# A graph network's node steps skewed deeper, attention's merges spread out, and first indices loaded ahead of table and constants

**Trace summary.** How to read it: one execution, slowest core, us unless ns; L and a number is a source line. 1 busy time by engine, 2 the same in 40 slices (tenths; PEclk the granted TensorE clock), 3 DMA queues, 4 the chain that set the end, 5 groups by cost and what they waited for, 6 DMA issues and landing times. The chain is left out here.

```text
span 10508.3 us, 186491 instructions
## 1 busy us (share of the span) xinstructions
PE 6738.4 (64%) x44080; PEld 5814.6 (55%) x44080; DVE 5113.5 (49%) x10177; ACT 3432.7 (33%) x11766; POOL 7513.8 (72%) x6864
## 2 busy tenths in 40 slices
PE   1355555555554699999996577777775455555553
PEld 1244444444442488888883477777773255555553
DVE  3344444444444533333334677878785533333333
ACT  0122222222221244444442355555552133333333
POOL 5688888888886577777772577777772277777776
PEclk6677777777776899999997899999997677777776
DMA  6444444444446644444443466666663222222222
GB/s 191 73 54 54 54 54 54 54 52 54 54 54 134 194 132 131 132 135 132 133 132 107 134 180 177 180 179 180 180 179 92 94 80 80 80 80 80 80 80 80
DMA packets 1050246, 1150.33 MB, mean 109 GB/s; under 512 B 309721, under 2 KB 788124, under 8 KB 1049856
## 3 DMA queue, kind: packets, MB, share of 16 engines
q0 software_dynamic: 429632, 591.51, 28.9%
q1 hardware_dynamic: 568870, 531.76, 16.7%
q10 hardware_dynamic: 51648, 25.96, 0.9%
HBM read 820.56 MB, written 328.04 MB: 109 GB/s over the span
## 5 line engine op out<-in xcount | busy, mean ns | idle before, releaser
L436 POOL DMA_INDIRECT acc<-edge_sums,edge_ix x1568 | 2421.9, 1545 | 535.0 <-issue 290.7
L803 POOL DMA_INDIRECT edge_rows<-kv,edge_ix x1568 | 1534.5, 979 | 526.4 <-issue 452.2
L803 POOL DMA_INDIRECT edge_rows<-a,edge_ix x1568 | 1483.1, 946 | 510.0 <-issue 464.2
L803 POOL DMA_INDIRECT edge_rows<-types,edge_ix x1568 | 1483.0, 946 | 502.9 <-issue 471.1
L476 PE MATMUL edge_sum_psum<-edge_weighted,edge_equal 128*128 128x128 f32 x3136 | 512.5, 316 | 1362.8 <-ACT edge_weighted L492 1362.8
L476 PEld LDWEIGHTS edge_sum_psum<-edge_weighted,edge_equal 128*128 128x128 f32 x3136 | 465.4, 228 | 1378.2 <-issue 1378.2
L947 DVE TENSOR_TENSOR edge_spread<-edge_rel,edge_place_psum 128x512 f32<-128x512 bf16 x784 | 503.6, 684 | 1230.4 <-PE edge_msg_psum L891 1221.6
L465 PE MATMUL edge_row_psum<-edge_tab,edge_spread 128*128 x6272 | 920.8, 307 | 0.0
L465 PEld LDWEIGHTS edge_row_psum<-edge_tab,edge_spread 128*128 128x128 f32 x6272 | 843.2, 216 | 109.2 <-issue 109.2
L888 PEld LDWEIGHTS edge_msg_psum<-rows_tab,edge_spread 128*128 128x128 f32 x6272 | 777.7, 195 | 193.5 <-issue 193.5
L1017 PE MATMUL edge_in_psum<-keep_ident,edge_rows 128*128 128x128 f32 x1568 | 332.2, 348 | 853.6 <-DMA edge_rows<-types,edge_ix 851.6
(11 more groups left out here) (184 smaller groups left out, 13455.2 us busy)
## 6 DMA issues: line engine op xcount, KB each, us to landing
edge_rel<-rel SPq DMA_DIRECT2D x196, 512.0 KB
hot<-edge_hot SPq DMA_DIRECT2D x392, 256.0 KB
edge_hot<-hot SPq DMA_DIRECT2D x392, 256.0 KB
edge_rel<-rel SPq DMA_DIRECT2D x392, 128.0 KB
edge_far<-far SPq DMA_DIRECT2D x98, 512.0 KB
acc<-pro_zero ACTq DMA_DIRECT2D x56, 448.0 KB
acc<-edge_sums,edge_ix POOLq DMA_INDIRECT x1568
node_in<-acc SPq DMA_DIRECT2D x56, 448.0 KB
```

The costliest lines, as they stand in the source:

```text
L436: pool.indirect_dma_start(out=t[f"acc{e % ACCS}"][:, :], out_offset=bass.IndirectOffsetOnAxis(ap=ix[:, h, e:e + 1], axis=0), in_=sums[:, h ...
L803: pool.indirect_dma_start(out=self.rows[:, h, e, :], out_offset=None, in_=table[:, :], in_offset=bass.IndirectOffsetOnAxis(ap=self.ix[:, h ...
```

**Starting point.**

| what | value |
|---|---|
| time, median of 3 runs (lowest to highest) | 10494.84 us (10492.33 to 10508.22) |
| the profiled execution's own time, its span | 10510.06 us, 10508.3 us |
| PE (TensorE) busy | 6738.4 us (64%) |
| DVE (VectorE) busy | 5113.5 us (49%) |
| ACT (ScalarE) busy | 3432.7 us (33%) |
| POOL (GpSimd) busy | 7513.8 us (72%) |
| gathers of attention (POOL, L803 from `kv`), 1568 of them | busy 1534.5 us, 979 ns each, idle before them 526.4 us, of which issue 452.2 us |
| mean granted clock of TensorE | 0.821 |

**Reference program.**

```python
# layer 1: a weighted sum of projected rows
x = layernorm(x + segment_sum(edge_weight * (x @ W.T + b)[dst], src))
# layer 2: a message per edge, summed by dst, then an update
m = relu(concat(x[src], x[dst], edge_weight1) @ W_msg + b_msg)
x = layernorm(x + x @ W_res + relu(concat(x, segment_sum(m, dst)) @ W_upd + b_upd))
# layer 3: attention with 4 heads of 32, softmax over the edges of a dst
q, k, v = x @ Wq + bq, x @ Wk + bk, x @ Wv + bv
w = segment_softmax(sum_head(q[dst] * k[src]) / sqrt(32), dst)
x = layernorm(x + segment_sum(v[src] * w, dst) + x @ Wr + br)
# layer 4: one of 4 linear maps by edge type, maximum by dst
x = layernorm(x + x @ W[4] + bias[4] + segment_max((x @ W[type] + bias[type])[src], dst))
```

**Change tried.** The diff, cut to its core. In `node_phase` the work on a step's statistics, its scaling and its transposed copy become stages of their own, with buffers for two steps, and run one step further ahead. In `edges_sum1` and `edges_max3` the first index loads are issued ahead of the constants and the table, and the sums' buffer is cleared after the first indices are computed. In `edges_attend2` ScalarE's `widen` stands ahead of `collect`, and VectorE's four merges of a quad stand between its other operations, at the head of its order, where they stood together near the end.

```diff
--- before.py
+++ after.py
@@ -571,8 +571,8 @@
...
-        stats, mv = m.sb("stats", [P, STEP, 6]), m.sb("mv", [P, STEP, 2])
-        dev, inv, shift = m.sb("dev", [P, STEP]), m.sb("inv", [P, STEP]), m.sb("shift", [P, STEP])
+        stats, mv = m.sb("stats", [P, STEP, 6]), m.sb("mv", [P, 2, STEP, 2])
+        dev, inv, shift = (m.sb(x, [P, 2, STEP]) for x in ("dev", "inv", "shift"))
...
@@ -624,7 +624,7 @@
...
-            in_steps(sp, [(load, 3)] + ([(store, 0)] if stores else []))
+            in_steps(sp, [(load, 4)] + ([(store, 0)] if stores else []))
...
@@ -686,13 +686,23 @@
...
-            in_steps(pe, ([(multiply, 0)] if cat else []) + ([(aggregate, 2)] if acc is not None else []) + ([(turn, 1)] if cat else []))
+            in_steps(pe, ([(multiply, 0), (turn, 1)] if cat else []) + ([(aggregate, 3)] if acc is not None else []))
...
         @block.scalar
         def _(act):
-            def root_and_copy(n, h, k):
+            def root(n, h, k):
                 act.wait_ge(mv_made, made(n))
-                act.activation(dev[:, :], mv[:, :, 1], ACT.Sqrt, bias=keep.eps[:, :]).then_inc(dev_made, 1)
+                if n >= 2:
+                    act.wait_ge(shift_made, free(n))
+                act.activation(dev[:, h, :], mv[:, h, :, 1], ACT.Sqrt, bias=keep.eps[:, :]).then_inc(dev_made, 1)
+
+            def copy_turned(n, h, k):
+                act.wait_ge(tr_made, made(n))
+                if n >= 2:
+                    act.wait_ge(mm_made, STEP * free(n))
+                act.copy(xT[:, h, :], tr_ps[:, 0:STEP * P]).then_inc(xT_made, 1)
+
+            def scaled(n, h, k):
                 act.wait_ge(shift_made, made(n))
                 if n >= 2:
                     if cat:
@@ -700,15 +710,10 @@
                     else:
                         act.wait_ge(to_landed[h], landed_before(k, STEP))
                 for b in range(STEP):
-                    rows = act.activation(xh[:, h, b, :], xin[0][:, h, b, :], ACT.Identity, scale=inv[:, b:b + 1], bias=shift[:, b:b + 1])
+                    rows = act.activation(xh[:, h, b, :], xin[0][:, h, b, :], ACT.Identity, scale=inv[:, h, b:b + 1], bias=shift[:, h, b:b + 1])
                 rows.then_inc(xh_made, 1)
-                if cat:
-                    act.wait_ge(tr_made, made(n))
-                    if n >= 2:
-                        act.wait_ge(mm_made, STEP * free(n))
-                    act.copy(xT[:, h, :], tr_ps[:, 0:STEP * P]).then_inc(xT_made, 1)
-
-            in_steps(act, [(root_and_copy, 1)])
+
+            in_steps(act, [(root, 2), (copy_turned, 1), (scaled, 2)] if cat else [(root, 2), (scaled, 1)])
 
         @block.vector
         def _(v):
@@ -734,7 +739,7 @@
...
-            def normalise(n, h, k):
+            def moments(n, h, k):
                 v.wait_ge(in_landed[h], landed(k, len(ins)))
                 y = xin[0][:, h, :, :]
                 if layer == 1:
@@ -751,17 +756,19 @@
                 for b in range(STEP):
                     st = v.bn_stats(stats[:, b, :], y[:, b, :])
                 after(st)
-                if n >= 1:
-                    v.wait_ge(dev_made, made(n - 1))
+                if n >= 2:
+                    v.wait_ge(dev_made, free(n))
                 v.nop(nofuse=True)
                 for b in range(STEP):
-                    ag = v.bn_aggr(mv[:, b, :], stats[:, b, :])
+                    ag = v.bn_aggr(mv[:, h, b, :], stats[:, b, :])
                 ag.then_inc(mv_made, 1)
+
+            def shifts(n, h, k):
                 v.wait_ge(dev_made, made(n))
-                if n >= 1:
-                    v.wait_ge(xh_made, made(n - 1))
-                after(v.reciprocal(inv[:, :], dev[:, :]))
-                v.scalar_tensor_tensor(shift[:, :], mv[:, :, 0], -1.0, inv[:, :], ALU.mult, ALU.mult).then_inc(shift_made, 1)
+                if n >= 2:
+                    v.wait_ge(xh_made, free(n))
+                after(v.reciprocal(inv[:, h, :], dev[:, h, :]))
+                v.scalar_tensor_tensor(shift[:, h, :], mv[:, h, :, 0], -1.0, inv[:, h, :], ALU.mult, ALU.mult).then_inc(shift_made, 1)
 
             def add_bias(n, h, k):
                 if n >= 2:
@@ -773,7 +780,7 @@
...
-            in_steps(v, ([(add_bias, 0)] if cat and layer != 1 else []) + ([(ratios, 2)] if layer == 3 else []) + [(normalise, 1)] + ([(add_bias, 0)] if layer == 1 else []))
+            in_steps(v, [(moments, 2)] + ([(ratios, 3)] if layer == 3 else []) + ([(add_bias, 0), (shifts, 2)] if cat else [(shifts, 1)]))
...
 class Gathered:
@@ -823,12 +830,12 @@
...
         @block.sync
         def _(sp):
-            sp.dma_start(tab[:, 0:NB, :], t["ranked1"][:, 0:D].rearrange("(b p) f -> p b f", p=P)).then_inc(tab_in, 16)
-            sp.dma_start(w_dist[:, :], a["w_dist"]).then_inc(consts_in, 16)
-            sp.dma_start(place_row[:, :], a["place_row"]).then_inc(consts_in, 16)
-
             def load_ix(n, h, k):
                 g.load_indices(sp, a["src_pt"], n, h, k)
+                if isinstance(n, int) and n == 0:
+                    sp.dma_start(w_dist[:, :], a["w_dist"]).then_inc(consts_in, 16)
+                    sp.dma_start(place_row[:, :], a["place_row"]).then_inc(consts_in, 16)
+                    sp.dma_start(tab[:, 0:NB, :], t["ranked1"][:, 0:D].rearrange("(b p) f -> p b f", p=P)).then_inc(tab_in, 16)
...
@@ -968,15 +975,14 @@
...
-        turned_in, run_made, turned, back_made, hot_made, red_made, copied, ix_made, cleared, consts_in, place_made = (
-            m.sem(x) for x in ("turned_in", "run_made", "turned", "back_made", "hot_made", "red_made", "copied", "ix_made", "cleared", "consts_in", "place_made"))
+        turned_in, run_made, turned, back_made, hot_made, red_made, copied, ix_made, cleared, run_cleared, consts_in, place_made = (
+            m.sem(x) for x in ("turned_in", "run_made", "turned", "back_made", "hot_made", "red_made", "copied", "ix_made", "cleared", "run_cleared", "consts_in", "place_made"))
...
         @block.sync
         def _(sp):
-            sp.dma_start(place_row[:, :], a["place_next"]).then_inc(consts_in, 16)
...
             def load_ix(n, h, k):
                 if any_yet(free(n)):
...
                 sp.nop(nofuse=True)
                 sp.dma_start(src[:, h, :], a["src_pt"][:, bass.ds(n * TILES, TILES)]).then_inc(ix_of[h], 16)
                 sp.dma_start(typ[:, h, :], a["typ_pt"][:, bass.ds(n * TILES, TILES)]).then_inc(ix_of[h], 16)
+                if isinstance(n, int) and n == 0:
+                    sp.dma_start(place_row[:, :], a["place_next"]).then_inc(consts_in, 16)
...
@@ -1063,10 +1071,8 @@
...
         @block.vector
         def _(v):
-            v.memset(acc[:, 0, :], 0.0).then_inc(cleared, 1)
-            v.memset(run[:, 1, QE - 1:QE], 0.0).then_inc(cleared, 1)
-            v.wait_ge(place_made, 1)
-            v.wait_ge(cleared, 2)
+            v.memset(run[:, 1, QE - 1:QE], 0.0).then_inc(run_cleared, 1)
+            v.wait_ge(run_cleared, 1)
...
                 v.wait_ge(ix_of[h], landed(k, 2))
@@ -1074,6 +1080,9 @@
                     for s in g.rows_in[h]:
                         v.wait_ge(s, landed_before(k, QUAD))
                 v.scalar_tensor_tensor(g.ix[:, h, :], src[:, h, :], float(RELS), typ[:, h, :], ALU.mult, ALU.add).then_inc(ix_made, 1)
+                if isinstance(n, int) and n == 0:
+                    v.memset(acc[:, 0, :], 0.0).then_inc(cleared, 1)
+                    v.wait_ge(place_made, 1)
...
@@ -1276,7 +1285,7 @@
...
-            pipelined(act, [(at_group(exps), 4), (collect, 6), (widen, 5), (at_group(copy_exps), 4), (at_group(fades), 5)])
+            pipelined(act, [(at_group(exps), 4), (widen, 5), (collect, 6), (at_group(copy_exps), 4), (at_group(fades), 5)])
...
         @block.vector
         def _(v):
@@ -1286,21 +1295,25 @@
             v.wait_ge(cleared, 3)
             v.wait_ge(consts_in, 16 * 2)
 
-            def spreads(n, h, k, j):
+            def spread_low(n, h, k, j):
                 q = QUADS * n + j
                 v.wait_ge(rel_in[j % 2], landed(2 * n + j // 2, 1))
                 if any_yet(free(q)):
                     v.wait_ge(q_made, free(q))
-                for half in range(2):
-                    ins = v.tensor_scalar(spread[:, j % 2, half, :], rel[:, j % 2, :], keep.iota[:, half:half + 1], None, ALU.is_equal)
-                ins.then_inc(spread_made, 1)
-
-            def scores(n, h, k, j):
+                v.tensor_scalar(spread[:, j % 2, 0, :], rel[:, j % 2, :], keep.iota[:, 0:1], None, ALU.is_equal)
+
+            def spread_high(n, h, k, j):
+                v.tensor_scalar(spread[:, j % 2, 1, :], rel[:, j % 2, :], keep.iota[:, 1:2], None, ALU.is_equal).then_inc(spread_made, 1)
+
+            def products(n, h, k, j):
                 q = QUADS * n + j
                 v.wait_ge(q_made, made(q))
                 v.wait_ge(g.rows_in[h][j], landed(k, QUAD))
                 prod = q_ps[j % 2][:, :].rearrange("p (t f) -> p t f", f=D)
```

(25 more changed lines are left out.)

**Outcome.** The edit saved 2.4% of the run time.

The changed kernel takes 10247.6 us (median of 4 runs, 10241.43 to 10252.59) against 10496.78 us before: a ratio of 0.9761, 95% interval 0.9744 to 0.9778, or 249 us less. Its profiled execution took 10251.06 us, with a span of 10249.3 us. In the page's line of busy times GpSimd's is 43 us shorter than before (7513.8 us); the rest of the 259 us between the two profiled spans is idle time of GpSimd that went.

The account below looks back on a forecast made before the run. GpSimd's row of indirect transfers was taken to bound the kernel; savings of 55 + 65 (node phases), 28 + 20 (indices) and 47 (attention) make 215 us, so about 10280 us, range 10210 to 10380 us.

Parts of the forecast that it names:

- GpSimd's transfers bound the kernel: Whole kernel: GpSimd's row of indirect transfers bounds it; its waits are time lost, and the rest hardly moves.
- Node phases two and three: Skew takes scaling, transposing and copying off the path; 5 us left of some 10 us a step, about 65 and 55 us saved.
- Phases one and four together: First and fourth node phases: together they give 0.
- Indices first: First gather of the message stage: 28 us of 59.9 us saved; indices in the maximum stage: 20 us of 28.7 us.
- Attention: Attention stage: 40 us of GpSimd's 59.8 us wait for weighted values and 7 us in the draining, 47 us saved.
- the ring of reducing, collecting and widening: Attention: ScalarE waits 59.2 us for the reduction over 128 collections in the second group's stretch; widening first opens this loop.
- merges that no longer wait for one another: Attention: VectorE's merges lose a quarter of a microsecond each behind one another; part of the 47 us.
- The strongest way to slower: Attention: early merges wait for collections; 0.6 us on each of 392 quads loses 235 us, about 10520 us; chance of slower 0.04.

**Why the prediction came out near, and where it missed.**

It forecast 10280 us, by 215 us of gains; the kernel took 10247.6 us. The main cause is the skew of the node steps: with the node phases alone put back the kernel took 10395.0 us, 147 us of the 249. Doubling ScalarE's scaling in the second and third phases cost 91 us in the kernel before and nothing in the changed one. So ScalarE's scaling, and with it the chain from VectorE's statistics to TensorE's product, left VectorE's path.

- *GpSimd's transfers bound the kernel, so its waits are what counts.* This held for the most part: the differences of the stretches between its last transfers make up the 259 us between the two profiled spans. But 43 of them are not waits: GpSimd's own busy time fell from 7513.8 to 7470.6 us, most of it in attention.
- *Node phases two and three: 5 of some 10 us of VectorE's wait a step left, 120 us saved net of a longer filling.* The mechanism was right, the size too small: 180 us (85.6 and 94.4). In phase three VectorE waited 10.5 us a step for the product (146.7/14), and now waits 4.2 us for the product and the aggregation ((48.2 + 10.4)/14); in phase two it is 9.9 us (138.1/14) and 4.3 us ((42.0 + 18.2)/14). That is 27 us more than the forecast's 5 us a step. Some 10 us more are VectorE's waits for ScalarE's roots (5.1 us in either phase before, 0.7 us in both after), which the forecast left out. And it took 20 us off for the longer filling (5 us in 28 steps are 140 us). The filling is longer, by 20 us in phase three (42.8 us from attention's last merge to the first scatter before, 63.0 us after), but what is done ahead is spared at the end: from the eleventh step's first scatter to the last step's it took 75 us before and takes 32 us now, 43 us less, where three steady steps are 20 us shorter. So the filling costs about nothing net.
- *Phases one and four together: no change.* Wrong; they lost 33 us (15.1 and 18.1). The statistics run a step earlier on the same two input buffers, and a load must still wait for the scaling two steps back. VectorE's waits for loads went from 6.4 to 22.0 us and from 44.3 to 88.2 us. A third input buffer in these two phases took the kernel to 10205.1 us, and the two phases to 222.9 and 153.9 us (230.5 and 151.0 before the change).
- *Indices first: 28 and 20 us.* Too much; the waits for the first gather fell by 19.0 us (32.1 to 13.1) and 11.2 us (25.1 to 13.9). All three gathering stages now begin 13 to 14 us after the last transfer of the stage ahead, which was 14.4 us for attention before the change too: the part that loading first can't take away was left out. And in the message stage the second group's first gather now waits 5.0 us for its indices, whose load is issued behind the table's; before the change it did not wait for them.
- *Attention: 47 us, by opening the ring of reducing, collecting and widening, and by merges that no longer wait for one another.* It gave 83 us (63.5 in the gathers, 19.3 in the draining), and the first of the two reasons failed for the gathers. With the merges spread and ScalarE's order left as before the kernel took 10261.7 us, 14 us above the full change, and a group of 16 gathers took 20.3 us, against 20.2 us in the full change and 20.9 us before; with widening first and the merges together it took 10410.0 us, 162 us above the full change, and a group 21.9 us. ScalarE's wait for the reduction, which the forecast read as the cost of a loop, was idle time off the path: with the merges spread and ScalarE's order as before it was 559.2 us in 1600 us, more than the 503.4 us before the change. The limit was VectorE, whose merges stood about 0.23 us each behind one another; in the changed kernel it waits for the gathers (71.4 us in 1600 us), which now bound the stage, as forecast. Widening first pays in the draining alone: from the last gather to the last merge it took 43.4 us without it and 27.2 us with it.

  The sizes were off as well. Idle time ahead of the gathers fell by 26.0 us (526.4 to 500.4), where the forecast took 40 us. The other 37.6 us, which it put at nothing, are shorter gathers: their busy time fell from 1534.5 to 1496.9 us, and those over 1.05 us went from 219 to 54 of 1568. Each of the 219 overlapped one of VectorE's spreads, against 325 of the 1349 shorter ones. Before, the two spreads of a quad stood back to back, and now a merge stands between them; with the merges put together again there were 255 such gathers, and with the merges spread but ScalarE's order as before 78.
- *The strongest way to slower: early merges hold each quad.* It didn't happen: in 1600 us VectorE's idle time ahead of merges fell from 210 to 96 us.

The Trainium skill, page "SBUF — State Buffer", section "Who interferes with whom", says that a `tensor_scalar` of VectorE in a two-port mode and an operation of GpSimd shut each other out of a pair of SBUF ports. The spreads are `tensor_scalar` operations, and the overlaps above agree with it; no run shows that they work in that mode, and that it lengthens the gathers was not tried by itself.

The near total owes something to luck, misses of both signs: 60 and 36 us too little for the node phases and attention, 33 and 17 us too much for phases one and four and the indices.

**What to carry to other kernels.**

Where one engine's row of transfers runs through everything, cut the span at its last transfer of each stage and price each stage over its whole length, filling and draining among it. A longer filling is not a cost by itself: what is done ahead is missing at the end. A stage skewed one step deeper may need one more buffer for what it reads first: here its loads came onto the path, and a third buffer won 42 us. When two reorderings of one loop come together, try each alone: here one gave the gain in the gathers, and the other alone lengthened them from 2060.9 to 2163.5 us. And a wait costs time only where its engine has none to spare: about 2.1 us a group for products lengthened attention while VectorE was the limit, and cost nothing once the gathers were.

**What the runs showed of the hardware.**

In the kernel before, a gather by GpSimd in attention took 0.95 us (median) and never over 0.99 us where it met none of VectorE's spreads from bfloat16. The 219 that took over 1.05 us all met one, but 325 shorter ones did too.

After a pause of 2.59 us of TensorE, 16 products took 3.54 us at a mean granted clock of 0.54 of 2.4 GHz, so mostly at the lower of its two levels, 1.2 GHz; after a pause of 0.92 us they took 2.68 us at 0.73. The median of all such sixteens before the change is 1.95 us. The stage's mean granted clock was 0.97 before, and 0.88 with widening first alone, where such pauses were 2.9 us a group.
